# Offset convolution by rows in TensorE's column groups, ScalarE's table load ahead of transfers, and zero products at the start

## The diff under test

Each of the four groups of 32 output columns now convolves eight rows of the image with all nine taps; the groups hold different pixels and nothing is added up across them. Two transposes of 128 x 128 bring the result to pixels by offsets. The convolution of an image is cut at taps 3 and 7: the previous image's turning and the next image's transposes are placed in the cuts. The weights arrive padded with zeros to 32 columns, and the biases already repeated over the partitions. ScalarE issues two transfers, not nine, before its table load; the zero lines between the images are written from SyncE's queue after the constants. TensorE does nine products of zeros while it waits for its first data, and the field's memset no longer waits for all others.

```diff
         @block.scalar
-            load(ident_sb[:, :], ident, early)
-            act.wait_ge(s.zeroed, 2)
-            load(woff_sb[:, :, 0:OFFS], w_offset.rearrange("a b c o -> c (a b) o"), early)
-            load(boff_sb[:, :], rows_of(b_offset, OFFS), early)
-            load(fold_sb[:, :], fold, early)
-            for m in range(IMAGES + 1):
-                act.dma_start(lines[m * PITCH:m * PITCH + HALO]..., zero[0:GAP_PARTS, :])
+            act.dma_start(ident_sb[:, :], ident).then_inc(s.early_loaded, 16)
+            act.dma_start(woff_sb[:, :, :], w_offset).then_inc(s.early_loaded, 16)
...
             for m in range(IMAGES):
                 if m + 2 < IMAGES:
                     std_image(m + 2)
-                evacuate_conv(m, 0)
-                evacuate_conv(m, 1)
                 if m + 1 < IMAGES:
                     evacuate_xnT(m + 1)
-                if m == 1:
+                evacuate_conv(m)
+                if m == 2:
                     mask_image(0)
-                if m == 2:
+                    act.wait_ge(s.zeroed, N_CLEARED)
                     hi_part(0, 0)
                     hi_part(1, 1)
...
         @block.tensor
+            pe.wait_ge(s.zeroed, 1)
+            for _ in range(WARMING):                  # 9
+                nc.tensor.matmul(bank[7][:, 0:2 * P], zero[0:ZERO_ROWS, 0:P], zero[0:ZERO_ROWS, 0:2 * P],
+                                 start=True, stop=True)
             pe.wait_ge(s.early_loaded, 16 * N_EARLY)
-            pe.wait_ge(s.zeroed, N_CLEARED)
...
-            def convolve(m, h):
-                for k in range(TAPS):
-                    g = (k + h) % 4
-                    last = nc.tensor.matmul(
-                        bank[2 + h][32 * g:32 * g + 32, :], woff_sb[:, k, :],
-                        xnT[:, m % 2, 16 * h + k // 3:16 * h + k // 3 + 16, k % 3:k % 3 + SIDE],
-                        start=(k < 4), stop=(k + 4 >= TAPS))
+            def convolve(m, taps):
+                for k in taps:
+                    for g in range(4):
+                        row = QUARTER * g + k // 3
+                        last = nc.tensor.matmul(
+                            bank[2 + m % 2][GROUP * g:GROUP * (g + 1), 0:2 * P], woff_sb[:, k, :],
+                            xnT[:, m % 2, row:row + QUARTER, k % 3:k % 3 + SIDE],
+                            start=(k == 0), stop=(k == TAPS - 1))
...
-            def fold_groups(m, h):
-                for b in range(4):
-                    last = nc.tensor.matmul(bank[5][:, c0:c0 + OFFS], conv_sb[:, h, b * P:(b + 1) * P], fold_sb[:, :],
-                                            start=True, stop=True)
+            def turn_offsets(m):
+                for j in range(2):
+                    last = nc.tensor.transpose(bank[5 + m % 2][:, j * P:(j + 1) * P], conv_sb[:, m % 2, j, :], ident_sb[:, :])
...
             transpose_image(0)
+            pe.wait_ge(s.zeroed, N_CLEARED)
             for m in range(IMAGES):
-                convolve(m, 0)
-                convolve(m, 1)
+                convolve(m, range(0, 3))
+                if m > 0:
+                    turn_offsets(m - 1)
+                convolve(m, range(3, 7))
                 if m + 1 < IMAGES:
                     transpose_image(m + 1)
-                if m == IMAGES - 1:
-                    pe.wait_ge(s.tables_ready, 3)
-                    transpose_hats(0, 0)
-                fold_groups(m, 0)
-                fold_groups(m, 1)
+                convolve(m, range(7, TAPS))
+            pe.wait_ge(s.tables_ready, 3)
+            transpose_hats(0, 0)
+            turn_offsets(IMAGES - 1)
```

More of the change, by code:

```diff
@@ L105 @@
 LN_C_EPS, LN_T_EPS = 1e-6, 1e-5
-N_CONSTS = 9
-N_EARLY = 4
-N_CLEARED = 12
+N_CONSTS = 10
+N_EARLY = 2
+N_CLEARED = 11
+FIELD_CLEARED = 4
+QUARTER = 8
+WARMING = 9
 SLOW_LINKS = 55
@@ L138, in window_constants @@
     spread = np.concatenate([spread, last.reshape(2 * SLOT, 2 * Q)], axis=1)
-    fold = np.zeros((4, 32, OFFS), np.float32)
-    fold[:, np.arange(OFFS), np.arange(OFFS)] = 1
     base = np.zeros((BANDS, P, 2 * TAPS + 2), np.float32)
@@ L166, in window_constants @@
         "spread": spread,
-        "fold": fold.reshape(P, OFFS),
         "base": base,
@@ L177, in program @@
 def program(nc, x_rows, x_tiles, w_offset, b_offset, filt, gate_w, gate_b, experts,
-            rel, spread, fold, base, ident, before, table, dest, padding, out):
+            rel, spread, base, ident, before, table, dest, padding, out):
     with ExitStack() as ctx:
@@ L196, in program @@
         spread_sb = sb("spread_sb", [2 * SLOT, 3 * Q], BF16)
-        fold_sb = sb("fold_sb", [P, OFFS])
         ident_sb = sb("ident_sb", [P, P])
@@ L205, in program @@
         padding_sb = sb("padding_sb", [BLOCK // PAD_RUN, PAD_RUN, ROW], I32)
-        woff_sb = sb("woff_sb", [C, TAPS, 32])
+        woff_sb = sb("woff_sb", [C, TAPS, GROUP])
         boff_sb = sb("boff_sb", [P, OFFS])
@@ L231, in program @@
         rs8 = sb("rs8", [P, BANDS])
-        conv_sb = sb("conv_sb", [P, 2, 512])
+        conv_sb = sb("conv_sb", [P, 2, 2, P])
         near = sb("near", [P, BANDS * 2 * TAPS])
@@ L410, in image_rows @@
             return x_nat[:, m * BPI:(m + 1) * BPI, :]
-        def rows_of(ap, n):
-            return ap.rearrange("(one o) -> one o", one=1).broadcast_to([P, n])
         def is_far(eng):
@@ L430, in load_consts @@
             def load_consts():
+                load(boff_sb[:, :], b_offset)
                 load(rel_sb[:, :], rel)
@@ L438, in load_consts @@
                 load(gw_sb[:, :], gate_w)
-                load(gb_sb[:, :], rows_of(gate_b, EXPERTS))
+                load(gb_sb[:, :], gate_b)
             def store_lines(m, first, n, stored):
@@ L454, in _ @@
             load_consts()
+            sp.wait_ge(s.zeroed, 1)
+            for m in range(IMAGES + 1):
+                sp.dma_start(lines[m * PITCH:m * PITCH + HALO].rearrange("r j c -> (r j c)").rearrange(
+                    "(p n) -> p n", p=GAP_PARTS), zero[0:GAP_PARTS, :]).then_inc(s.gap_written, 16)
             def load_windows(b, q, image, row):
@@ L580, in _ @@
             nc.gpsimd.memset(zero[:, :], 0.0).then_inc(s.zeroed, 1)
-            nc.gpsimd.memset(woff_sb[:, :, :], 0.0).then_inc(s.zeroed, 1)
             nc.gpsimd.memset(eps_c[:, :], LN_C_EPS).then_inc(s.zeroed, 1)
@@ L704, in _ @@
         def _(act):
-            def load(dst, src, loaded):
-                act.dma_start(dst, src).then_inc(loaded, 16)
-            early = s.early_loaded
-            load(ident_sb[:, :], ident, early)
-            act.wait_ge(s.zeroed, 2)
-            load(woff_sb[:, :, 0:OFFS], w_offset.rearrange("a b c o -> c (a b) o"), early)
-            load(boff_sb[:, :], rows_of(b_offset, OFFS), early)
-            load(fold_sb[:, :], fold, early)
-            for m in range(IMAGES + 1):
-                act.dma_start(lines[m * PITCH:m * PITCH + HALO].rearrange("r j c -> (r j c)").rearrange(
-                    "(p n) -> p n", p=GAP_PARTS), zero[0:GAP_PARTS, :]).then_inc(s.gap_written, 16)
+            act.dma_start(ident_sb[:, :], ident).then_inc(s.early_loaded, 16)
+            act.dma_start(woff_sb[:, :, :], w_offset).then_inc(s.early_loaded, 16)
             def std_image(m):
@@ L723, in evacuate_xnT @@
             def evacuate_xnT(m):
-                at_least(act, s.conv_psum, (m - 1) * 2)
+                at_least(act, s.conv_psum, m - 1)
                 for h in range(2):
@@ L730, in evacuate_xnT, with evacuate_conv @@
                         ACT.Copy).then_inc(s.xnT_ready, 1)
-            def evacuate_conv(m, h):
-                at_least(act, s.fold_psum, m * 2 + h - 1)
-                act.wait_ge(s.conv_psum, m * 2 + h + 1)
-                for b in range(4):
+            def evacuate_conv(m):
+                act.wait_ge(s.conv_psum, m + 1)
+                at_least(act, s.fold_psum, m - 1)
+                for j in range(2):
                     nc.scalar.activation(
-                        conv_sb[:, h, b * P:(b + 1) * P].rearrange("g (t dy dx) -> g t dy dx", t=TILES, dy=TILE),
-                        bank[2 + h][:, b * P:(b + 1) * P].rearrange("g (dy t dx) -> g t dy dx", dy=TILE, t=TILES),
+                        conv_sb[:, m % 2, j, :].rearrange("g (t dy dx) -> g t dy dx", t=TILES, dy=TILE),
+                        bank[2 + m % 2][:, j * P:(j + 1) * P].rearrange("g (dy t dx) -> g t dy dx", dy=TILE, t=TILES),
                         ACT.Copy).then_inc(s.conv_ready, 1)
@@ L762, in copy_y @@
                 nc.scalar.activation(ysp[:, slot, 0:n], bank[slot][0:Q, 0:n], ACT.Copy).then_inc(s.y_ready, 1)
-            act.wait_ge(s.zeroed, 4)
+            act.wait_ge(s.zeroed, 3)
             nc.scalar.activation(warm[:, :], ones[:, :], ACT.Sqrt).then_inc(s.warmed, 1)
             std_image(0)
-            act.wait_ge(s.zeroed, N_CLEARED)
+            act.wait_ge(s.zeroed, FIELD_CLEARED)
             evacuate_xnT(0)
@@ L937, in offsets_image @@
             def offsets_image(m):
```

(44 more changed lines are left out.)

## What the kernel has to compute

```python
x = x + deformable_conv(_ln_c(x))        # the first block
t = t + moe(_ln_t(t))                    # 8 experts, the best 2 of each token

def deformable_conv(x):
    wi = conv3x3(x, w_offset) + b_offset     # 27 outputs a pixel: 9 dy, 9 dx, 9 masks
    o1, o2, m = split(wi, 3)
    mask = sigmoid(m)
    # bilinear samples of x at the 9 taps moved by (o1, o2), times mask
    return einsum("bkcp,fck->bfp", sampled, filt)
```

## The kernel as it stood

| what | value |
|---|---|
| time, median of 3 runs | 359.03 us (358.27 to 360.5) |
| span of the profiled execution | 357.6 us |
| TensorE busy | 299.6 us (84%) |
| VectorE / ScalarE / GpSimd busy | 252.1 / 219.1 / 210.3 us |
| TensorE on the chain that ended last | 73% |
| convolution (L1452) of the chain, whole span | 6% |
| folding (L1464) of the chain, whole span | 2% |
| table load of ScalarE's first function (L765) | starts at 7.47 us, 1.28 us |
| first work of TensorE | 10.57 us |

### One profiled run, no edit

One profiled execution on the slowest core, in us unless ns is written; L12 is line 12 of the kernel. 1 busy time (PEld: TensorE's weight loads), 2 busy tenths in 40 slices (PEclk: granted clock), 3 DMA queues, 4 the chain that ended last, 5 costly groups with the idle time before them and its releaser, 6 DMA issues.

```text
span 357.6 us, 10264 instructions
## 1 busy us (share of the span) xinstructions
PE 299.6 (84%) x2497; PEld 260.3 (73%) x2497; DVE 252.1 (70%) x1080; ACT 219.1 (61%) x627; POOL 210.3 (59%) x314
## 2 busy tenths in 40 slices
PE   0799929999999999999999989988679979999300
PEld 0345519888888889888988878887678979999300
DVE  2984244778888888888888888767557754565664
ACT  1145444767676676767676756658377656777722
POOL 5101322247767677777676666537776777777750
PEclk9999956999999999999999999999899999999755
DMA  7947802212222222222222322421325543334945
GB/s 200 280 158 279 356 32 87 81 73 94 91 94 88 99 88 101 95 85 98 92 95 94 99 86 85 106 74 50 80 82 97 132 129 107 97 101 105 387 177 176
DMA packets 34571, 44.08 MB, mean 123 GB/s; under 512 B 6492, under 2 KB 25951, under 8 KB 34400
## 3 DMA queue, kind: packets, MB, share of 16 engines
q1 hardware_dynamic: 27360, 33.65, 30.1%
q0 software_dynamic: 4320, 8.43, 7.2%
q10 hardware_dynamic: 2848, 1.51, 1.5%
HBM read 30.11 MB, written 13.91 MB: 123 GB/s over the span
## 4 chain that ended last, share of the span: by engine, by line
PE 73%; issue 8%; ACT 8%; DVE 4%; POOL 2%; ACTq 2%; DMA 1%; DVEq 1%; POOLq 0%
PE bank L1547 19%; PE bank L1537 18%; PE bank L1607 9%; PE bank L1599 8%; PE bank L1452 6%; ACT samp L791 6%; PE bank L1486 3%; PE bank L1591 2%; POOL result L637 2%; PE bank L1464 2%; PE bank L1440 1%; DMA y_more<-result 1%; PE bank L1561 1%; PE bank L1557 1%; PE bank L1475 1%
## 5 line engine op out<-in xcount | busy, mean ns | idle before, releaser
L637 POOL DMA_INDIRECT result<-y,rows_in x71 | 70.6, 995 | 23.5 <-issue 17.0
L1547 PE MATMUL bank<-filt_sb,samp 128*128 128x128 f32 x576 | 77.0, 282 | 4.5 <-ACT samp L791 3.9
L1537 PE MATMUL bank<-S,xwin 100*128 100x144 f32 x512 | 80.0, 307 | 0.0
L1547 PEld LDWEIGHTS bank<-filt_sb,samp 128*128 128x128 f32 x576 | 70.0, 193 | 9.4 <-ACT samp L791 8.3
L629 POOL DMA_INDIRECT routed<-payload,slot x64 | 63.3, 989 | 22.6 <-issue 15.7
L1537 PEld LDWEIGHTS bank<-S,xwin 100*128 100x128 f32 x512 | 69.4, 194 | 8.2 <-issue 7.3
L762 ACT ACTIVATE ysp<-bank 100x512 f32<-100x512 f32 (+1 forms) x96 | 46.6, 486 | 30.1 <-PE bank L1486 29.0
L981 DVE TENSOR_TENSOR S<-ysp,bank 100x512 f32<-100x512 f32 (+1 forms) x96 | 52.9, 552 | 12.7 <-ACT ysp L762 7.4
L816 ACT ACTIVATE hid<-bank,w_blk 128x128 f32<-128x128 f32 x142 | 44.4, 364 | 27.7 <-PE bank L1599 26.9
L791 ACT ACTIVATE samp<-bank 128x432 f32<-128x432 f32 (+1 forms) x96 | 47.1, 491 | 21.2 <-PE bank L1537 20.1
L613 POOL TENSOR_TENSOR rest<-hat 128x180 f32<-128x180 f32 x32 | 16.6, 519 | 61.7 <-ACT hat L748 61.7
(11 more groups left out here) (141 smaller groups left out, 448.4 us busy)
## 6 DMA issues: line engine op xcount, KB each, us to landing
xwin<-lines SPq DMA_DIRECT2D x64, 120.0 KB
xwin<-lines SPq DMA_DIRECT2D x32, 160.0 KB
rows_in<-routed SPq DMA_DIRECT2D x71, 64.5 KB, 2.0
w_all<-in_experts SPq DMA_DIRECT2D x4, 642.0 KB, 10.7
x<-in_x_tiles SPq DMA_DIRECT2D x1, 2048.0 KB, 11.5
wide<-result SPq DMA_DIRECT2D x4, 512.0 KB, 5.3
wide<-in_x_rows SPq DMA_DIRECT2D x3, 512.0 KB, 8.7
lines<-wide SPq DMA_DIRECT2D x3, 512.0 KB, 7.0
```

What stands on the lines that cost most here:

```text
L637: nc.gpsimd.indirect_dma_start(result, bass.IndirectOffsetOnAxis(rows_in[:, slot, C:C + 1].bitcast(U32), 0), y[:, slot, :], None, bounds_c ...
L1537: last = nc.tensor.matmul(bank[5 + (par + g) % 2][:, i * TAPS * TT:(i + 1) * TAPS * TT], xwin[:, q, t, :], weights[:, t], start=True, stop ...
L1547: last = nc.tensor.matmul(bank[7][:, 0:C], samp[:, par, j, :], filt_sb[:, order[j], :], start=(j == 0), stop=(j == TAPS - 1))
```

## On the chip

New time over old: 0.9891, so faster.

The changed kernel takes 354.4 us (median of 6 runs, 354.01 to 355.76), the kernel before 358.5 us in the same comparison: ratio 0.9891, 95% interval 0.9862 to 0.9921. It is faster by 4.1 us, not by the 10.7 us that were predicted. The span of the profiled run is 352.5 us, 5.1 us less than before; about 1 us of that is the difference between single runs and the medians.

A forecast was written before the change was run, and what follows sets the result against it. The change was taken to act in the first 48 us, before the band loop, where TensorE runs nearly without a gap and VectorE is close behind. 359.0 - 12.2 + 1.5 = 348.3 us, 8 in 10 between 345 and 353.

The forecast's parts named there:

- the new convolution's own length: Before the band loop: nine rounds of half the columns take about 4.0 us, not 4.42; two transposes save some 1.4 an image.
- The four column groups do overlap: Strongest way to a slower kernel: short products do not overlap, some 15 us an image, whole near 390; slower 0.03.
- the earlier table load: Start: ScalarE no longer issues seven other transfers first; VectorE's wait shrinks from 2.81 to some 0.4 us, VectorE moves 2.4 ahead.
- the zero products as a warm-up: Before the first convolution: if zero products have raised TensorE's rate by then, it costs 4 us, not 7.
- about VectorE's pace: Preparation: TensorE then needs about 5.2 us an image, near VectorE's 4.97.
- the last convolution near 29 us: Preparation: the last normalisation ends near 24.1 us, the last convolution near 29.
- first spreading: End of preparation: mask, hats, split and transposes end last; hats' spreading starts near 31.5 us instead of 43.71, 12.2 earlier.
- transfers under way at the branch: At the branch: x tiles and expert weights still loading may stretch the 4.67 us gap; about 1.5 us taken off the gain.
- the loop and the experts keep their length: After the branch: band loop and experts keep their lengths, so only the preparation and the gap change the sum.

## Looking back

### Why the prediction was right in its direction and wrong in its size

**The main cause.** The kernel became 4.1 us faster because the preparation ahead of the branch got shorter: TensorE's wait at the branch begins at 40.64 us instead of 47.79. It became no more than that because 1.8 us of these 7.15 go back in the branch itself, where TensorE idles 6.47 us instead of 4.67 while the expert weights are still under way at 429 GB/s, and because the preparation did not get as short as forecast. With the three causes below taken away together (warming products of 0.7 that do raise TensorE's rate, the field's copy ahead of the next deviation on ScalarE, expert weights sent behind the branch) the kernel took 350.5 us.

**Right: the new convolution's own length.** Nine rounds were put at about 4.0 us an image and the turning at 1.4 us less than the folding. Measured: 4.16 us, and 0.37 instead of 1.70. The four column groups do overlap: without it the forecast put an image at some 15 us.

**Nearly right: the earlier table load.** VectorE was to move 2.4 us ahead; its first reciprocal came 1.94 us earlier (7.25 instead of 9.19), the last normalisation 1.84. The wait shrank by 2.44 us as forecast (2.81 to 0.37), but the statistics ahead of it were ready 0.5 us later. With this part alone, in the kernel before, the time was 356.98 us, 1.75 us less. The remaining 2.35 us of the gain are the other edits', as a difference of two comparisons; the new convolution alone was not run.

**Not met: the zero products as a warm-up.** The forecast made the first convolution 4 us if they raised TensorE's rate. They did not: they ran 8.04 us, and in the convolution after them four weight loads, one for each column group, still came every 0.43 us up to 15.21 us, against 0.23 later. That is about twice the later spacing, hence the lower of the two levels (1.2 against 2.4 GHz); the granted clock on record reads 1.00 there and does not show it. Seven of the first convolution's nine taps took 4.67 us. Without the zero products the doubling came at 15.04 us. They held the first transposes to 9.57 us, where the data stood ready earlier: 8.27 us without them. Nine products over 128 rows of 0.7 took 6.85 us and left the higher rate to the first convolution: seven taps in 3.23 us. The Trainium skill's page "TensorE: Matmul & The Clock Gate" (Part 1) has it that the engine is throttled by default and that activity releases it; the denser products agree with it, while the 8 us of products over 40 rows of zeros did not raise the rate here.

**The step that failed: TensorE "about VectorE's pace", the last convolution near 29 us.** The forecast let each convolution follow VectorE's normalisation of its own image, and so put the end of the last one 4.9 us behind the last normalisation. That normalisation ended at 24.66 us, 0.6 us behind the forecast; the last convolution ended at 34.47. The hats then end the preparation as foreseen, 2.5 us behind it, so their first spreading is at 36.95 us, not 31.5: 5.45 us of the 6.1 that the forecast missed. What the runs show in place of VectorE's pace is TensorE's own work, 5.55 us an image (4.16 + 0.37 + 1.02 of transposes) against VectorE's 4.97, from a late start. The miss of 5.5 us at the last convolution has three parts:

- 1.4 us are in the forecast's own sum. A first convolution from 10.8 us (13.23 - 2.4), 4 us long, and three images at 5.2 us each end at 30.4 us, not 29.
- 1.5 us are terms that were too small, 5.2 instead of 5.55 us an image above all. With the products of 0.7, the reordered copy and the later expert weights the first convolution did start at 10.86 us at the higher rate, and the last one still ended at 31.91.
- 2.6 us, from 31.91 to 34.47, are the lower rate at the start and the order on ScalarE together.

The last two hide each other. On ScalarE the copy of the next image's field stands behind the deviation of the image after it, and that needs VectorE's statistics one image further. In the changed kernel TensorE was so slow at first that its weight loads waited only 0.23 us for this copy. With the products of 0.7 alone the second image's transposes were done at 15.06 us, the copy waited for the deviation at 16.89, and TensorE idled 2.15 us: the second convolution started at 18.22 us instead of 18.69, the branch came 0.44 us earlier, and the time was 355.0 us. So taking away the lower rate alone gained next to nothing; the order behind it costs nearly the same.

**Right in kind, too small for its own schedule: the branch.** 1.5 us were taken off for transfers under way at the branch; the gap grew by 1.8. That the sizes agree is luck, as the branch was forecast near 35.6 us (47.79 - 12.2) and came at 40.64. The x tiles, which the forecast counted among these transfers, had landed by about 38.8 us; the expert weights had not. In the four runs with the expert weights ahead of the branch it was reached between 40.20 and 40.64 us, and the loop started at 47.1 us or later; a branch at 36 us with these transfers was not run, but as they run to about 44 us it would, by an estimate from these rows, have waited for them too:

| what was changed in the changed kernel | branch, us | gap, us | loop starts, us |
|---|---|---|---|
| nothing | 40.64 | 6.47 | 47.11 |
| no zero products | 40.38 | 7.04 | 47.43 |
| products over 128 rows of 0.7 | 40.20 | 7.81 | 48.01 |
| mask behind the second image | 40.38 | 9.31 | 49.69 |
| expert weights behind the branch | 42.17 | 4.98 | 47.15 |
| products, ScalarE's order, expert weights | 38.09 | 5.32 | 43.41 |

The gap follows the end of the transfers: the DMA share from 44 to 46 us is 0.29, 0.37, 0.81 and 1.16 in the first four rows, and the loop starts in the same order. That the transfers lengthen the gap is what the last two rows show, 4.98 and 5.32 us with the expert weights behind the branch. That the engines wait for code there is inferred: packets of the instruction queues lie in the gap, in the changed kernel from 42.0 to 46.5 us. With idle DMA they lie closer together, from 49.5 to 51 us in the kernel before (branch at 47.79). The Trainium skill's page "Runtime: NRT & Kernel Launch" (Instruction fetch mechanics) says that a taken branch out of the current window forces a DMA fetch before execution goes on; the packets in the gap of 4.67 us of the kernel before are in line with it. How the transfers would slow the fetch stays open.

**Right: the loop and the experts keep their length**, 305.1 us before and 305.4 after.

**Open.** The new ScalarE order alone, and each pair of the three edits, were not run; how their gain splits is read from one trace (2.55 us ahead of the branch, 1.15 in the gap). Without the zero products the kernel took 356.44 us, 2 us more, and its trace has 1.87 us of idling behind the branch that no run explains.

### What to carry to other kernels

Before a stage is said to run at another engine's pace, add up its own engine's work from its start: here the forecast's own terms gave 30.4 us, not 29. Before a stage is credited with a faster engine, follow the next buffer copy on the helper engine in program order: what stands ahead of it there, and for which later data, sets the pace as soon as the first engine stops doing so. Two limits side by side look like no limit: the products of 0.7 and the later expert weights each gained nothing alone that the medians show, and 3.9 us together with the reordered copy. A branch that is reached earlier meets other transfers; place large loads that are needed late behind it.

### What the runs showed of the hardware that was not expected

Nine products over 40 rows of zeros, 8.04 us long, left TensorE at its lower rate; nine over 128 rows of 0.7 did not. Whether the rows or the values did it was not separated. The granted clock of the windows reads 1.00 from 0 to 15 us in every run, while the spacing of weight loads in the first convolution of the changed kernel (four every 0.43 us, later every 0.23) shows half of that; the rate there is read from the spacing. With the same code up to that point, the doubling came at 15.21 us in one run, at 16.92 in another and after 17.34 in a third. And at the branch TensorE idles 4.67 to 4.98 us with idle DMA, and 6.47 to 9.31 us with the expert weights under way.
